# Written-out expert turns, and a wait moved from a turn's end into the next turn

### What does this kernel compute?

```python
combine = routing weights of the 8 best experts per token, (tokens, 32)
def expert_step(acc, xs):
    w_gu, w_d, c_e = xs                  # (192, 256), (256, 96), (tokens,)
    gu = x @ w_gu.T
    g, u = jnp.split(gu, 2, axis=-1)
    h = jax.nn.silu(g) * u
    acc = acc + h @ w_d.T * c_e[:, None]
    return (acc, None)
out, _ = jax.lax.scan(expert_step, jnp.zeros_like(x), (gate_up_proj, down_proj, combine.T))
x = _layernorm(x + out)
```

### Which lines change?

On every engine the loop over the later turns becomes a Python loop, so that each turn's instructions stand in the program by themselves and the conditions on the turn are decided when the program is built. TensorE's wait for the last addition of a turn is dropped from the turn's end; the next turn's first down product now waits for the same count (`r * 2 * CHUNKS` at item 0).

```diff
--- before.py
+++ after.py
@@ -1641,7 +1641,7 @@
                                 load_routing(r + 1, m + HELD - ITEMS)
 
                     turn(0, True)
-                    with sp.Fori(0, TURNS - 2) as r:
+                    for r in range(TURNS - 2):
                         turn(r + 1, True)
                     turn(TURNS - 1, False)
                     for c in range(CHUNKS):
@@ -1665,11 +1665,11 @@
                             if first and m == 4:
                                 rest_of_features(pool, CHUNKS - 1)
                             if not first and m > HALF + BLOCKS and m % BLOCKS == 1:
-                                with pool.If(r > TURNS - 2):
+                                if r > TURNS - 2:
                                     e_root((m - HALF) // BLOCKS - 1)
 
                     turn(0, True)
-                    with pool.Fori(0, TURNS - 1) as r:
+                    for r in range(TURNS - 1):
                         turn(r + 1, False)
                     e_root(CHUNKS - 1)
 
@@ -1692,7 +1692,7 @@
                             elif first:
                                 gate(r + 1, m + 2 - ITEMS)
                             else:
-                                with act.If(r < TURNS - 1):
+                                if r < TURNS - 1:
                                     gate(r + 1, m + 2 - ITEMS)
                             if first and m == LOGITS_AT:
                                 exponents(act, CHUNKS - 1)
@@ -1700,7 +1700,7 @@
                     for m in range(2):
                         gate(0, m, True)
                     turn(0, True)
-                    with act.Fori(0, TURNS - 1) as r:
+                    for r in range(TURNS - 1):
                         turn(r + 1, False)
 
                 @block.vector
@@ -1757,7 +1757,7 @@
                             elif first:
                                 multiply(r + 1, m + LAG - ITEMS)
                             else:
-                                with dve.If(r < TURNS - 1):
+                                if r < TURNS - 1:
                                     multiply(r + 1, m + LAG - ITEMS)
                             if first and m == 0:
                                 finish_rows(dve, "transpose", last - 1, 5)
@@ -1796,7 +1796,7 @@
 
                             c, at = (m - HALF) // BLOCKS, m % BLOCKS
                             if not first and c > at and at < 2:
-                                with dve.If(r > TURNS - 2):
+                                if r > TURNS - 2:
                                     if at == 0:
                                         moments(c - 1)
                                     else:
@@ -1809,7 +1809,7 @@
                     finish_rows(dve, "moments", last)
                     multiply(0, 1, True)
                     turn(0, True)
-                    with dve.Fori(0, TURNS - 1) as r:
+                    for r in range(TURNS - 1):
                         turn(r + 1, False)
                     moments(CHUNKS - 1)
                     layer_norm(CHUNKS - 2)
@@ -1838,7 +1838,7 @@
                     def down(r, m):
                         b, c, k3 = place(r, m)
                         pe.wait_ge(s_hlo, r * ITEMS + m + 1)
-                        if k3 == 0 and m:
+                        if k3 == 0 and (r or m):
                             pe.wait_ge(s_acc, r * 2 * CHUNKS + m // BLOCKS)
 
                         for j in range(CT):
@@ -1855,7 +1855,7 @@
                             elif first:
                                 up(r + 1, m + LAG - ITEMS)
                             else:
-                                with pe.If(r < TURNS - 1):
+                                if r < TURNS - 1:
                                     up(r + 1, m + LAG - ITEMS)
                             if first and m == 0:
                                 finish_columns(pe, "transpose", last - 1, 5)
@@ -1866,14 +1866,13 @@
                             if first and m == ROUTED:
                                 finish_columns(pe, "transpose", last, 5)
                             down(r, m)
-                        pe.wait_ge(s_acc, (r + 1) * 2 * CHUNKS)
 
                     last = CHUNKS - 1
                     up(0, 0, True)
                     back_to_tokens(pe, GROUPS - 1, last)
                     up(0, 1, True)
                     turn(0, True)
-                    with pe.Fori(0, TURNS - 1) as r:
+                    for r in range(TURNS - 1):
                         turn(r + 1, False)
```

### Where does the old version spend its time?

How to read it: one execution, slowest core, us unless ns; L and a number is a source line. 1 busy time by engine, 2 the same in 40 slices (tenths; PEclk the granted TensorE clock), 3 DMA queues, 4 the chain that set the end, 5 groups by cost and what they waited for, 6 DMA issues and landing times. The chain is left out here.

```text
span 1632.6 us, 19970 instructions
## 1 busy us (share of the span) xinstructions
PE 1340.2 (82%) x7148; PEld 788.2 (48%) x7148; DVE 1039.2 (64%) x1565; ACT 819.8 (50%) x1140; POOL 610.9 (37%) x478
## 2 busy tenths in 40 slices
PE   4176686888687798773899999998899999999996
PEld 1031242344234434453534435343368888888886
DVE  2387996999599998236372552724677555455546
ACT  3567757855783663212386675866643222222221
POOL 3288788578677765020000000000113223232233
PEclk8676777999799899897899999999999999999998
DMA  5143442333243332000000000000051332221111
GB/s 173 40 154 107 157 143 95 130 125 125 79 148 121 130 124 77 0 21 0 2 1 3 1 1 2 1 2 30 3 131 41 111 89 91 88 92 63 54 63 58
DMA packets 67456, 117.42 MB, mean 72 GB/s; under 512 B 7712, under 2 KB 17184, under 8 KB 67360
## 3 DMA queue, kind: packets, MB, share of 16 engines
q1 hardware_dynamic: 67360, 116.19, 21.8%
HBM read 109.61 MB, written 6.55 MB: 71 GB/s over the span
## 5 line engine op out<-in xcount | busy, mean ns | idle before, releaser
L1258 ACT ACTIVATE probs<-banks 128x1024 f32<-128x1024 f32 (+3 forms) x320 | 269.0, 894 | 145.3 <-PE banks L1504 86.2
L551 DVE TENSOR_TENSOR_SCAN h<-decay,h_last,banks 128x512 f32<-128x512 f32 x256 | 324.3, 1267 | 1.4 <-ACT decay L312 0.9
L223 POOL TENSOR_TENSOR h<-h,c_rep 128x1024 f32<-128x1024 f32 x128 | 302.2, 2362 | 53.1 <-DVE h L551 45.0
L709 PE MATMUL banks<-du,pick 128*128 128x512 f32 x256 | 157.4, 637 | 105.5 <-DVE h L551 81.5
L1662 POOL TENSOR_TENSOR e_h_lo<-e_hid,e_h_hi 128x512 fp32r<-128x512 f32 x96 | 124.3, 1295 | 296.0 <-ACT e_h_hi L1689 296.0
L312 ACT ACTIVATE decay<-decay,a_rep 128x512 f32<-128x512 f32 x256 | 177.0, 716 | 104.5 <-DMA decay<-step_sizes 103.7
L1682 ACT ACTIVATE e_silu<-banks 128x512 f32<-128x512 f32 x96 | 57.3, 597 | 295.0 <-PE banks L1835 295.0
L541 DVE TENSOR_TENSOR banks<-banks,b_rep 128x512 f32<-128x512 f32 x256 | 173.1, 676 | 47.2 <-PE banks L709 46.4
L1501 PE MATMUL banks<-qT,kT 128*128 128x512 bf16 (+3 forms) x640 | 167.6, 361 | 25.0 <-issue 14.0
L1724 DVE TENSOR_TENSOR e_gu<-e_silu,banks 128x512 f32<-128x512 f32 x96 | 65.9, 687 | 173.2 <-PE banks L1835 169.9
L709 PEld LDWEIGHTS banks<-du,pick 128*128 128x128 f32 x256 | 54.6, 216 | 207.5 <-DVE h L551 153.1
(11 more groups left out here) (252 smaller groups left out, 2645.8 us busy)
## 6 DMA issues: line engine op xcount, KB each, us to landing
decay<-step_sizes SPq DMA_DIRECT2D x256, 256.0 KB
e_c_ring<-routing_weights SPq DMA_DIRECT2D x64, 192.0 KB, 2.9
e_c_ring<-routing_weights SPq DMA_DIRECT2D x64, 128.0 KB, 3.0
step_sizes<-v SPq DMA_DIRECT2D x4, 1024.0 KB, 4.9
e_c_ring<-routing_weights SPq DMA_DIRECT2D x64, 64.0 KB, 2.5
gu_raw<-in_gu_wT_dram SPq DMA_DIRECT2D x4, 768.0 KB, 4.7
e_gu_raw<-in_gu_wT_dram SPq DMA_DIRECT2D x4, 768.0 KB, 5.6
x_tok<-in_x_dram SPq DMA_DIRECT2D x4, 512.0 KB, 7.7
```

The lines of the kernel that those rows point to most:

```text
L223: pool.tensor_tensor(h[:, Q % HELD, j:j + 2, :], h[:, Q % HELD, j:j + 2, :], c_rep[:, c % 2:c % 2 + 1, :].broadcast_to([P, 2, CHUNK]), ALU ...
L551: dve.tensor_tensor_scan(h[:, Q % HELD, j, :], decay[:, K % DECAYS, :], banks[:, U + K % 4, :], h_last[:, column(K)], ALU.mult, ALU.add).t ...
L709: pe.matmul(banks[:, U + K % 4, :], pick[:, j % 2, i, :], du[:, s, j // 2, :], start=True, stop=True).then_inc(s_uf, 1)
L1258: act.activation(probs[:, u % RING, 2 * hp:2 * hp + 2, off:], banks[:, 2 * (w % 2):2 * (w % 2) + 2, off:], ACT.Exp).then_inc(s_exp, 1)
```

### How long did it take before?

| | |
|---|---|
| median of 3 runs | 1636.52 us (1634.87 to 1637.38) |
| the profiled execution | 1634.43 us, span 1632.6 us |
| PE busy over the span | 1340.2 us (82%) |
| DVE, ACT, POOL busy | 1039.2, 819.8, 610.9 us |
| line 1835, up products, each of the groups with buffer 0 weights | x192, 396 ns (394 for xT_lo) |
| instruction queues q8 and q14 | 54 and 42 packets, 0.88 and 0.34 MB |

### Faster or slower?

Change in run time: -0.53%.

The changed kernel takes 1629.4 us (median of 5 runs, 1623.99 to 1630.69) where the kernel before takes 1637.38 us in the same comparison (5 runs, 1634.87 to 1638.32). The ratio is 0.9947, with a 95% interval of 0.9930 to 0.9963: 8.0 us less by the medians. That is faster, inside the predicted range, and 2.1 us more of a gain than the 5.9 us of the sum. The ratio is not the quotient of the two medians (0.9951 here), and in this study the two lie up to 0.2% apart, so both are given.

What follows compares the result with a forecast made beforehand. TensorE was taken to set the pace in the experts' turns. Removing 5.6 us idle at three joins and about 0.1 us per restart, 5.9 us in all, gave 1636.5 - 5.9 = 1630.6 us, range 1628.0 to 1634.0.

Steps and rivals of the forecast that it cites:

- the 5.9 us of the sum: Predicted whole gain at the three joins between turns: 5.6 us of TensorE idle time plus about 0.1 us at each restart.
- the moved wait is free: At the joins, one item's up products (about 2.8 us) outlast the 1.4 us to the addition's end, so the wait costs nothing.
- the other engines' branches and computed waits: In the experts' turns, these lie in the slack of the engines other than TensorE; no gain was counted for them.
- no stalls from the added code: Three more turns of code, fetched once, expected without stalls; the opposite case, 3.5 us lost per turn, would give 1641.1 us.
- the restart: TensorE's first product after each join's pause takes 0.49 us instead of 0.39; about 0.1 us counted at each restart.
- the clock behind the pause: TensorE's granted clock in the experts' turns was taken as 1.00; no fall of the clock at the joins was counted.
- 0.54 us of the 1.98 us pause: At the join near 1416 us, 0.54 us pass between the addition's end at 1417.80 and TensorE's start at 1418.34.

### Why was the prediction right, and where its size was short?

**The main cause is the wait.** At the end of each turn TensorE stood still until VectorE had added the turn's last products to the tokens. The next turn's up products do not need the banks that the addition reads; only its first down product does, one item of up products later. With the loops kept and this wait alone moved, the kernel took 1629.13 us beside 1635.45 us of the kernel before (ratio 0.9944, 0.9926 to 0.9962), the same within the noise as the full change (1629.4 us, ratio 0.9947, 0.9930 to 0.9963). With all turns written out and the wait left at the turn's end it took 1634.23 us (ratio 0.9991, 0.9978 to 1.0003).

The traces say it more sharply, since the time from the experts' first down product to the end leaves out the scatter of the layers ahead:

| kernel (one trace for each figure) | first down product to the end, us |
|---|---|
| before | 424.4, 425.1, 424.9 |
| all turns written out, wait kept at the turn's end | 422.6 |
| loops kept, wait moved | 416.7 |
| TensorE alone written out, wait moved | 416.2 |
| changed (all written out, wait moved) | 416.0 |

Below, a join is the distance from the first down product of a turn's last item to that of the next turn's first item. The three joins sum to 20.50 us before and to 12.58 us in the changed kernel.

**Right: the moved wait is free.** The prediction said that an item's up products, 2.8 us, outlast the addition, 1.4 us after the last product. In the changed kernel the joins are 4.20, 4.19 and 4.19 us, the distance between two items in mid-turn.

**Right: the other engines' branches and computed waits cost nothing.** With TensorE alone written out and the wait moved, the joins were those of the changed kernel, 4.20, 4.19 and 4.19 us, and the time 1626.78 us.

**Right: no stalls from the added code.** The instruction queues moved 10 packets more, and TensorE is busy for 97.77 of 98 us in one of the written-out turns and 101.77 of 102 us in the next. The prediction counted three turns more of code; it is two, since the loop's turn already stood in the program once.

**Short: the restart.** The prediction added 0.1 us per pause to the idle time, and 0.26 us was measured. The join at 1416 us lost 6.42 - 4.19 = 2.23 us where the idle time is 1.98 us, 0.25 us more. The idle time counts from the last product's end, at 0.28 us, but in an unbroken stream the next product starts 0.12 us after its start. That is 0.16 us which the idle time leaves out, and the first product after the pause holds up the second by another 0.10 us (0.33 us instead of 0.23). With the wait kept and the turns written out the same sum gives 1.46 + 0.26 = 1.72 us, and 5.92 - 4.20 = 1.72 us was measured. Three pauses: 5.6 + 0.8 = 6.4 us instead of 5.9.

**Missed: the clock behind the pause.** The prediction took the granted clock as 1.00 from three stretches in mid-turn, none of which held a join. At the third join of the trace before the up products took 0.63 us instead of 0.39, the granted clock was 0.67 over 1521 to 1526 us, and the join was 1.57 us longer than the second. Two more traces of the same kernel had the fall at the second join, 7.91 and 7.87 us instead of 6.42. So one fall of about 1.6 us in each of three traces belongs to the sum: 6.4 + 1.6 = 8.0 us, and the joins of the first two traces differ by 20.50 - 12.58 = 7.92 us. The changed kernel's joins have no fall, and none of the three kernels with the wait moved has one between 1205 and 1600 us. The Trainium skill says under "TensorE: Matmul & The Clock Gate", Part 1: The HAM clock gate, that a monitor of how busy the array has been sets its clock, at half speed when idle. The traces agree: at the joins of the kernel before the half clock came only behind a pause of 1.96 to 1.98 us, and in the kernels without these pauses it did not come there at all. The Trainium skill adds there that the moment of the change to full clock varies from run to run. Here it was the fall that varied: it came at the third join in one run and at the second in two others of the same program.

**Partly luck: the closeness of the time.** The gain came out 2.1 us above the sum, but the forecast started from 1636.5 us, and the kernel before took 1637.38 us in the comparison. So the time missed by only 1.2 us. The 8.0 us by which the medians differ are also less exact than they look, since the interval of the ratio stands for a gain of 6 to 11.5 us. What bears out the sum of 8.0 us is the 7.92 us by which the joins differ in the traces.

**Not a cause of its own: the loop.** The prediction put 0.54 us of the 1.98 us pause down as time between the addition's end and TensorE's start. That was real, since with the turns written out the pause is 1.46 us and the start follows the addition by 0.06 us. But with the loop kept and the wait moved the first up product starts 0.12 us after the last down product, across the jump. So in these runs the loop costs something only where TensorE stands still in front of the jump. The Trainium skill says under "Runtime: NRT & Kernel Launch", Instruction fetch mechanics, that a taken branch to code which is not at hand stalls the engine until it is fetched, one reason to unroll; the 0.12 us across the jump show no such stall here, and unrolling brought nothing beside the moved wait.

**What stays open.** With the turns written out and the wait kept, the three joins sum to 17.74 us, 2.8 us less than before: 1.2 us of shorter pauses, and 1.6 us since no fall of the clock came in that one trace. The medians show 1.2 us, and their interval (3.6 us less to 0.5 us more) holds both. So what writing out is worth while the wait stays is not settled; beside the moved wait it brought nothing that was measured. Also, the end of the kernel, from the first down product of the third to last item on, took between 17.3 and 18.7 us in the eight traces. Most of that spread is the clock: the last item's twelve down products, behind the wait of 3.1 to 3.2 us for `h_lo`, started over 1.4 us at full clock and over up to 2.5 us with the half clock, in changed and unchanged kernels alike, and the 0.5 us by which the first two traces differ there can't be put down to the change.

### What carries over to other kernels?

A wait belongs in front of the instruction that reuses the buffer, not at the end of the stage. Move it first, since here that took one line changed and one taken out, and made the whole gain, while the written-out loops added nothing that could be measured. Price a pause of TensorE from start to start, across the gap and past the first products after it, and look at the granted clock right behind each pause and not in the steady stretches between them.

### What did the runs show of the hardware that I had not expected?

Behind a pause of TensorE of about 2 us the clock was halved in some cases and not in others. Over the kernel before (three traces), the written-out one with the wait at the turn's end (one trace), and the one with a wait behind every chunk of tokens (one trace), none of 28 pauses of 1.42 to 1.66 us for the addition was followed by it, three of six pauses of 1.96 to 1.98 us were, and eight of nine pauses of 2.23 to 3.96 us. Behind the last wait of 3.1 to 3.2 us for `h_lo`, which every kernel has, products ran at half clock in six of the eight traces. So the 0.5 us that the jump back added to a pause of 1.46 us may have cost more through the clock (1.6 us once in each trace) than by itself. This was seen in the counts, and no run isolates it.

A jump back in a loop of 576 matmuls showed no gap at all on TensorE (0.12 us from start to start, as between any two down products), as long as TensorE did not stand still in front of it.
